# A new engine order, other PSUM banks and longer rings in the second attention of a fused two-layer block

## What was changed

The steady loop of the second attention has a new order on all four engines. TensorE computes a tile's scores ahead of the turn of an attention output rather than behind it, and turns contexts and inputs five tiles ahead of the tile whose scores are being computed. The projection, the attention's turn and the tail's even products use bank t; the context, input and norm turns use k, together with the first half of the mixing; the halves of the turned probabilities use y and m. Rings of context, input, keys and queries hold three tiles, values and normalised inputs four. Semaphores of the turned probabilities are split by half. The rounding behind the norm goes from GpSimd to ScalarE. Three more contexts and three more inputs are turned while expert outputs are added up, and tile 1 is projected there; ten filler products become six. In the tail the order is new on all engines, and the 16 hidden roundings, before eight on VectorE and eight on ScalarE, are shared as the string `ROUNDED_BY` says: seven on GpSimd (P), six on ScalarE (A), three on VectorE (D). No arithmetic is left out.

```diff
-        xn = sb("xn", [P, 3, D])
-        cT = sb("cT", [P, 2, 2, 2, S])
-        xT = sb("xT", [P, 2, P])
-        ksb = sb("ksb", [P, 2, 2, S])
-        q = sb("q", [P, 2, 2, S])
-        k4 = sb("k4", [P, 2, 2, G, S])
...
-        vals = sb("vals", [P, 3, 2, HP, 2, DH + 1])
+        xn = sb("xn", [P, 4, D])
+        cT = sb("cT", [P, 3, 2, 2, S])
+        xT = sb("xT", [P, 3, P])
+        ksb = sb("ksb", [P, 3, 2, S])
+        q = sb("q", [P, 3, 2, S])
+        k4 = sb("k4", [P, 3, 2, G, S])
...
+        vals = sb("vals", [P, 4, 2, HP, 2, DH + 1])
...
+        p_prob, p_mix, p_out = (p_y, p_m), (p_k, p_y), (p_t, p_y)
         (zeroed, ready, xn_ready, cT_done, xT_done, cT_ready, xT_ready, qkv_done, k_ready, q_ready, v_ready, k4_ready,
...
+
...
+                pool.wait_ge(g_fine, t // 2 + 1)
+                nc.gpsimd.tensor_scalar(hid[:, t, :], hid[:, t, :], fine2[:, t:t + 1], MAGIC,
+                                        ALU.mult, ALU.add).then_inc(g_pool_rounded, 1)
+
...
-                if t in (0, 1, 6):
-                    pool.wait_ge(rooted, t + 1)
-                    normalise(min(t, 2))
+                if t in (0, 1, 3, 5, 7):
+                    pool.wait_ge(rooted, (t + 1) // 2 + 1)
+                    normalise((t + 1) // 2)
                 if t == 10:
-                    spread_keys(0, 0)
+                    spread_keys(0)
...
-            for s in range(NT + 1):
+            spread_keys(1)
+            for s in range(NT):
+                if s >= 3:
+                    spread_keys(s - 1)
+                if exists(s + 5, NT):
+                    normalise(s + 5)
+                if exists(s - 5, NT):
+                    inverse_root(s - 5)
                 if exists(s - 3, NT):
                     add_bias(s - 3, (s - 3) % 2)
                 if exists(s - 5, NT):
-                    norm_round(s - 5, (s - 5) % 2)
-                    norm_back(s - 5)
-                if s == 1:
-                    spread_keys(1, 1)
-                if s == 1:
-                    normalise(3)
-                if s >= 1 and exists(s + 3, NT):
-                    normalise(s + 3)
-                if exists(s - 4, NT):
-                    inverse_root(s - 4)
-                    norm(s - 4, s % 2)
-                if s >= 2 and exists(s, NT):
-                    spread_keys(s, s % 2)
-            inverse_root(13)
-            add_bias(14, 0)
-            norm(13, 1)
-            norm_round(12, 0)
-            norm_back(12)
-            add_bias(15, 1)
+                    norm(s - 5)
+                if exists(s - 6, NT):
+                    norm_back(s - 6)
             add_bias_2(0)
-            inverse_root(14)
-            norm_round(13, 1)
-            norm_back(13)
-            norm(14, 0)
...
+            hidden_round(0)
+            hidden_back(0)
+            inverse_root(14)
             hidden_back(1)
+            norm(14)
+            hidden_back(2)
+            hidden_round(2)
+            hidden_round(4)
             inverse_root(15)
-            add_bias_2(4)
-            norm(15, 1)
-            norm_round(14, 0)
+            norm(15)
+            hidden_round(7)
             norm_back(14)
+            norm_back(15)
+            hidden_round(9)
+            hidden_back(3)
+            hidden_round(10)
+            hidden_round(12)
             add_bias_2(5)
...
             def turn_context(t):
-                wait(pe, prT_ready, 2 * t - 5)
                 wait(pe, cT_ready, t)
-                nc.tensor.transpose(p_t[:, 0:P], cs[:, t, :], ident[:]).then_inc(cT_done, 1)
-
-            def turn_input(t, tp):
+                if t > 2:
+                    pe.wait_ge(xT_ready, t)
+                wait(pe, att_ready, t - 6)
+                nc.tensor.transpose(p_k[:, 0:P], cs[:, t, :], ident[:]).then_inc(cT_done, 1)
+
...
-            def project(t, tp):
...
+            def project(t):
                 pe.wait_ge(cT_ready, t + 1)
                 pe.wait_ge(xT_ready, t + 1)
-                wait(pe, hT_ready, t - 4)
-                wait(pe, oT_ready, t - 2)
+                wait(pe, oT_ready, t - 4)
...
-            def probs_T(t, tp, j):
-
+            def probs_T(t, j):
+
+                pe.wait_ge(exped, t + 1)
                 if j == 0:
-                    pe.wait_ge(xT_ready, min(t + 3, NT))
                     wait(pe, att_ready, t)
                 else:
-                    pe.wait_ge(exped, t + 1)
-                    pe.wait_ge(cT_ready, min(t + 3, NT))
-                    wait(pe, prT_ready, 2 * t - 1)
+                    wait(pe, x_new, t - 1)
+                    wait(pe, hid_ready, t - 3)
...
-                    wait(pe, x_new, t)
-                    wait(pe, hid_ready, t - 3)
-                    wait(pe, att_ready, t)
+                    pe.wait_ge(prT_ready[0], t + 1)
+                else:
+                    pe.wait_ge(xT_ready, min(t + 7, NT))
+                    wait(pe, hT_ready, t - 2)
...
             def turn_attention(t, tp):
                 pe.wait_ge(att_ready, t + 1)
-                pe.wait_ge(k_ready, min(t + 3, NT))
-                pe.wait_ge(q_ready, min(t + 3, NT))
-                pe.wait_ge(v_ready, min(2 * t + 6, 2 * NT))
-                wait(pe, hT_ready, t - 2)
-                wait(pe, oT_ready, t)
-                nc.tensor.transpose(p_k[:, 0:P], att[:, tp].rearrange("p n h e -> p (n h e)"), ident[:]).then_inc(aT_done, 1)
-
-            def out_proj(t, tp):
-                pe.wait_ge(oT_ready, t + 1)
-                wait(pe, hid_ready, t - 2)
-                nc.tensor.matmul(p_y[:, 0:D], oT[:, tp, :], w_c[:, 3, :], start=True, stop=True).then_inc(y_done, 1)
-
-            def turn_norm(t, tp):
-                pe.wait_ge(hr_ready, t + 1)
-                pe.wait_ge(oT_ready, min(t + 3, NT))
                 pe.wait_ge(k_ready, min(t + 5, NT))
                 pe.wait_ge(q_ready, min(t + 5, NT))
                 pe.wait_ge(v_ready, min(2 * t + 10, 2 * NT))
+                wait(pe, oT_ready, t)
+                nc.tensor.transpose(p_t[:, 0:P], att[:, tp].rearrange("p n h e -> p (n h e)"), ident[:]).then_inc(aT_done, 1)
...
+                pe.wait_ge(prT_ready[1], min(t + 2, NT))
...
+            def turn_norm(t, tp):
+                pe.wait_ge(hr_ready, t + 1)
+                pe.wait_ge(xT_ready, min(t + 10, NT))
+                pe.wait_ge(att_ready, min(t + 3, NT))
...
-                pe.wait_ge(g_odd_rounded, j + 1)
+                wait(pe, g_rounded, rounded("D", 2 * j + 1))
+                wait(pe, g_act_rounded, rounded("A", 2 * j + 1))
+                wait(pe, g_pool_rounded, rounded("P", 2 * j + 1))
...
-                if s in (2, 4):
-                    turn_context(s // 2 - 1)
-                if s in (6, 9):
-                    turn_input(s // 3 - 2, s // 3 - 2)
+                if s in (2, 3, 4):
+                    turn_context(s - 2)
+                if s in (6, 8, 9):
+                    turn_input((s - 5) // 2)
                 if s == 8:
-                    project(0, 0)
+                    project(0)
                 if s in (10, 12):
                     turn_ternary(s // 2 - 5)
+                if s == 11:
+                    turn_context(3)
+                if s == 12:
+                    project(1)
+                if s == 13:
+                    turn_input(3)
+                if s == 14:
+                    turn_context(4)
+                if s == 15:
+                    turn_input(4)
             pe.wait_ge(x_summed, NT)
             pe.wait_ge(turn_ready, NT)
             pe.wait_ge(zeroed, 3)
-            for s in range(1, NT + 1):
-                if s == 3:
-                    pe.wait_ge(tern_out, 2)
+            pe.wait_ge(tern_out, 2)
+            for s in range(1, NT):
+                if exists(s + 1, NT):
+                    project(s + 1)
+                if exists(s - 6, NT):
+                    turn_norm(s - 6, s % 2)
+                if exists(s - 4, NT):
+                    out_proj(s - 4, s % 2)
                 if exists(s - 3, NT):
-                    mix(s - 3, (s - 3) % 2, 1)
-                    mix(s - 3, (s - 3) % 2, 0)
-                if s >= 2 and exists(s, NT):
-                    turn_context(s)
-                if exists(s - 3, NT):
-                    turn_attention(s - 3, (s - 3) % 2)
-                if s >= 2 and exists(s, NT):
-                    turn_input(s, s % 2)
+                    mix(s - 3, 1)
+                    mix(s - 3, 0)
                 if exists(s - 6, NT):
                     up(s - 6, s % 2)
                 if s == 2:
-                    pe.wait_ge(tern_out, 2)
-                    busy(nc, p_y[:, 0:P], ident[:], ident[:], 10)
-                if exists(s - 1, NT):
-                    scores(s - 1, (s - 1) % 2)
-                if exists(s - 5, NT):
-                    turn_norm(s - 5, (s - 5) % 2)
+                    busy(nc, p_m[:, 0:P], ident[:], ident[:], 6)
+                scores(s - 1)
```

(254 more changed lines are left out.)

161 lines of the change are left out of this document (77 added, 84 removed).

## What the kernel has to compute

```python
x = x + tanh(g_ffn[0]) * experts(layernorm(x))                    # end of layer one
# L1 attention: 16 heads of width 8, 32 sequences of 64 tokens
q = layernorm(x) @ wq_w.T + wq_b;  k = ctx @ wk_w.T + wk_b;  v = ctx @ wv_w.T + wv_b
probs = softmax(q k^T / sqrt(8))
x = x + tanh(g_xattn[1]) * ((probs @ v) @ wo_w.T + wo_b)
# L1 feed-forward: ternary weights, activations rounded to 8 bits a row
def act_quant(x):
    scale = 127.0 / clip(max(abs(x), axis=-1), EPS, None)
    return clip(round(x * scale), -128, 127), scale
h = gelu(qlinear(layernorm(x, gamma, beta), w1, b1))              # 128 -> 512
x = x + tanh(g_ffn[1]) * qlinear(h, w2, b2)                       # 512 -> 128
```

## Where the time went without the edit

| | |
|---|---|
| profiled execution, device time | 402.16 us |
| its span in the trace | 399.4 us |
| busy in the span: PE, DVE, ACT, POOL | 367.3, 324.1, 258.0, 221.4 us |
| granted TensorE clock, mean | 0.987 |
| ahead of the second attention's steps (adding up expert outputs), last of it | 261 to 284 us |
| steps of the second attention, first to last scores | 284.7 to 362.7 us |
| tail | 364 to 399.4 us |

### One profiled run, no edit

How to read it: one execution, slowest core, us unless ns; L and a number is a source line. 1 busy time by engine, 2 the same in 40 slices (tenths; PEclk the granted TensorE clock), 3 DMA queues, 4 the chain that set the end, 5 groups by cost and what they waited for, 6 DMA issues and landing times. The chain is left out here.

```text
span 399.4 us, 10554 instructions
## 1 busy us (share of the span) xinstructions
PE 367.3 (92%) x3596; PEld 270.0 (68%) x3609; DVE 324.1 (81%) x921; ACT 258.0 (65%) x514; POOL 221.4 (55%) x389
## 2 busy tenths in 40 slices
PE   7699989999999999999999999999998889886675
PEld 6356656666666767677746888878777777675454
DVE  2999999899889998987574788655578898887896
ACT  2477767787777777767665222344478777787784
POOL 3655569656666666663422000036848888886850
PEclk9999999999999999999999999999999999999689
DMA  6979999900000000000000000000000000000003
GB/s 163 260 144 133 123 129 129 87 2 1 2 2 2 2 2 2 1 2 2 3 2 0 2 0 0 2 1 2 2 2 2 2 5 2 2 2 2 1 15 93
DMA packets 61035, 13.27 MB, mean 33 GB/s; under 512 B 51108, under 2 KB 60344, under 8 KB 60984
## 3 DMA queue, kind: packets, MB, share of 16 engines
q1 hardware_dynamic: 60196, 12.37, 21.2%
q10 hardware_dynamic: 660, 0.23, 0.2%
q0 software_dynamic: 128, 0.00, 0.0%
HBM read 11.55 MB, written 1.05 MB: 32 GB/s over the span
## 5 line engine op out<-in xcount | busy, mean ns | idle before, releaser
L407 POOL TENSOR_TENSOR a_rn<-a_ssq,neghalf 128x8 f32<-128x8 f32 x48 | 79.0, 1653 | 23.3 <-DVE a_ssq L1019 18.7
L90 POOL TENSOR_TENSOR nrow<-mrow 128x2 f32<-128x2 f32 x32 | 6.3, 196 | 55.8 <-DVE mrow L86 55.5
L1019 DVE TENSOR_REDUCE a_ssq<-q_home 128x8 f32<-128x512 f32 x48 | 32.2, 673 | 5.4 <-ACT q_home L798 5.2
L501 PE MATMUL a_x<-wkv_a,a_kvT 128*128 128x512 f32 x64 | 34.5, 621 | 1.4 <-ACT a_kvT L791 1.0
L804 ACT ACTIVATE kv_home<-a_x,maskcol 128x512 f32<-128x512 f32 x32 | 21.9, 685 | 18.8 <-PE a_x L501 18.8
L1372 POOL TENSOR_TENSOR b_k<-b_ksb,quad 128x256 f32<-128x256 f32 x32 | 18.9, 612 | 11.1 <-ACT b_ksb L1730 11.1
L423 POOL TENSOR_TENSOR a_yr<-a_ymv,eps_row 128x1 f32<-128x1 f32 x16 | 3.0, 189 | 37.8 <-DVE a_ymv L1062 37.8
L1894 DVE TENSOR_REDUCE b_mx<-b_s 128x16 f32<-128x1024 f32 x16 | 19.6, 1225 | 4.9 <-PE b_s L1534 4.9
L1038 DVE TENSOR_REDUCE a_mx<-a_s 128x4 f32<-128x512 f32 x32 | 22.0, 686 | 2.0 <-PE a_s L527 1.9
L816 ACT ACTIVATE kv_home<-a_m,cols 128x512 f32<-128x512 f32 x32 | 22.0, 686 | 0.6 <-PE a_m L515 0.5
L546 PE MATMUL a_m<-kv_home,p_home 128*64 128x65 f32 x512 | 22.0, 228 | 0.3 <-ACT p_home L826 0.3
(11 more groups left out here) (300 smaller groups left out, 1142.8 us busy)
## 6 DMA issues: line engine op xcount, KB each, us to landing
w_gu<-in_L_ffn_Wg_dram SPq DMA_DIRECT2D x4, 512.0 KB, 9.4
w_gu<-in_L_ffn_Wu_dram SPq DMA_DIRECT2D x4, 512.0 KB, 11.4
w_d<-in_L_ffn_Wd_dram SPq DMA_DIRECT2D x8, 256.0 KB, 7.2
out_dram<-xs SPq DMA_DIRECT2D x8, 128.0 KB, 1.8
xs<-in_x_dram SPq DMA_DIRECT2D x1, 640.0 KB, 8.8
cs<-in_ctx_dram SPq DMA_DIRECT2D x1, 640.0 KB, 10.2
wkv_a<-in_L_xattn_Wkv_dram SPq DMA_DIRECT2D x2, 256.0 KB, 5.9
nat<-in_L_ffn_w_dram SPq DMA_DIRECT2D x2, 256.0 KB, 3.3
```

The source lines that it names most:

```text
L407: nc.gpsimd.tensor_tensor(rn[:, tp, i, :], ssq[:, tp, i, :], neghalf[:, 0:H0], ALU.pow)\
L501: nc.tensor.matmul(p_x[:], kvT[:, tp, b * 2 * S:(b + 1) * 2 * S], wkv_a[:, INNER:2 * INNER], start=True, stop=True).then_inc(vproj_done, 1)
L1019: nc.vector.tensor_reduce(ssq[:, tp, i, :], sq[:, i, :].rearrange("p (h d) -> p h d", h=H0), AX.X, ALU.add).then_inc(reduced, 1)
```

## Forecast, written ahead of the run

The prediction took VectorE's work, 4.67 us a step, to bound the second attention's steps. Sum: 402.0 - 3.9 (steps) + 2.5 (start) - 2.4 (tail) = 398.2 us, range 393.5 to 403.

## Timing with the edit

Change in run time: -1.2%.

The changed kernel takes 397.69 us (median of four runs, 397.01 to 400.3); in the same measurement the kernel before took 402.47 us (median of four runs, 401.05 to 405.05). The ratio is 0.9884, 95% interval 0.984 to 0.9929. The forecast was 398.2 us. The profiled execution after took 397.01 us with a span of 394.9 us.

A forecast was written before the change was run, and what follows sets the result against it.

The forecast's parts named there:

- The three terms: Second attention's steps 3.9 us less, its start net 2.5 us later, the stretch behind the last scores 2.4 us less.
- one reason, why the steps get shorter: Second attention: TensorE computes scores only after turning the attention, so VectorE's maximum waits for a chain started in its step.
- Fifteen steps of 4.9 us: Second attention, first to last scores: fifteen steps give 73.5 us instead of 77.4, 3.9 us less.
- The bound: VectorE's work in the second attention's full steps, 4.67 us a step; steps of 4.9 us were expected near it.
- The start: While expert outputs are added up: added turns and projection, less some 0.5 us from fewer filler products; net 2.5 us later.
- the 3 counted: Ahead of the first scores: six more turns at 0.33 us, 2 us, and a projection, 1 us.
- The tail: Behind the last scores: VectorE loses five of eight hidden roundings, 3 us, of which 2.4 us count as won.
- The norm rounding: In the second attention's steps: 0.37 us leaves GpSimd for ScalarE, which comes to about 4.5 us.
- The feared ring: One bank's series of projection, copies and attention's turn: at 5.4 us steps gain nothing, kernel 404.5 us; slower 0.13.

## Looking back

### Why the prediction was right

The forecast was 398.2 us and the kernel took 397.69. The three terms had the right signs, but that the sum comes within 0.5 us is in part luck: in the traces the steps gave 2.3 us more than forecast, while the tail gave 0.6 less and untouched code ahead took 0.8 more. And one reason, why the steps get shorter, was only half of it.

**Main cause, the steps.** A step is one tile's turn in the loop, taken from one shift (VectorE's subtraction of the row maximum) to the next. In it VectorE divides the mixed values by their sums (attend), reads the first feed-forward product (`up` on TensorE, `hidden` on VectorE), and takes the row maximum of the scores. Before the change VectorE could not read `up` until TensorE, behind VectorE's own attend, had turned the attention and the next input. In the trace VectorE stood 0.49 us there on average in the eight full steps, and a step lasted 5.32 us. The change puts both `up` and the scores ahead of the turn; that wait is gone (0.1 us in nine steps), and a step lasts 4.79 us, of which VectorE works 96%. Two edits show it. With `up` alone put behind the turn again in the changed kernel, a step takes 5.75 us and the kernel 409.72 us (before 402.5, changed 397.7); a part of this may come from the bank that `up` and the turned probabilities share in the new kernel. With the scores alone put back there, a step takes 5.56 us and the kernel 413.16 us. So each of the two must be ahead: nothing that VectorE needs before its row maximum may stand behind what waits for attend.

**What the prediction named.** It said that VectorE's row maximum waits for scores that stand behind the attention's turn. That is half of it. In the old kernel the row maximum did not wait for the scores in the full steps at all; `hidden`, ahead of it, waited for `up`. Only the scores moved ahead in the old kernel makes it slower: 411.12 us, steps of 5.80 us, because they then wait 0.7 us for keys that GpSimd spreads, and push `up` back further, so that `hidden` waits 1.2 us. By the code it is the new banks that let `up` go ahead: it used to share bank y with the mixed values that attend reads. No run has the new order with the old banks or rings, so which of them is needed is not shown. The Trainium skill, Perfetto Trace Analysis, section Optimization Strategy, says that a gap which repeats on the engine that should be saturated can mean too little SBUF or PSUM for the next tile. The trace agrees in that such a gap, 0.49 us a step in front of `hidden`, is gone with the new banks and rings; but with the same banks and rings and `up` behind the turn it was 1.0 us, so the room alone does not close it.

**Size of the steps' gain.** Fifteen steps of 4.9 us were forecast, 3.9 us saved. From first to last shift it is 77.6 us before and 71.4 after, 6.2 us saved. The bound was right, the distance kept from it was too large: a full step is 4.79 us at 4.6 us of VectorE work, and the fifteen average 4.76 us.

**The start.** Forecast 2.5 us later: 3 for the added turns and the projection, less 0.5 for fewer filler products. The first shift comes 2.6 us later, counted from the first turn of the stage ahead, near the 3 counted. The filler products (TensorE work without use, between the first and the second scores) stand behind it; they take 1.50 us instead of 2.40, which gives back 0.9. Even so the second shift comes another 1.2 us later behind the first, which was not counted: TensorE stands 1.82 us for the input of tile 5, which GpSimd normalises only behind its last root and a spread of keys. With that one normalisation done earlier the second shift comes 1.1 us sooner and the kernel takes 394.81 us instead of 397.69.

**The tail** (behind the last shift). Forecast 2.4 us shorter, measured 1.8 (35.1 to 33.3 us) in the two traces; the changed kernel's tail took up to 34.2 us in the traces of variants that left it alone, so this is not sharper than about 1 us. It was put down to VectorE losing five roundings, 3 us. That is in part so: VectorE works 28.3 us there before and 26.3 after. But with all roundings shared as before, and the new orders kept, the kernel takes 404.36 us, 5.5 to 6.7 us more than with GpSimd's share (without and with its longest run), and in its one trace the tail takes 38.0 us. There TensorE waits 4.4 us for ScalarE's roundings, 0.2 with GpSimd's share. ScalarE has taken over the norm roundings, and eight hidden roundings come on top; that this is what makes it late is a reading, for no run has the old share with the norm roundings back on GpSimd. In that trace the orders with the old share are also worse than the old tail (38.0 against 35.1 us), so the tail's new orders and GpSimd's share have to come together. The Trainium skill, Perfetto Trace Analysis, section Optimizing Scalar/DVE Operations, warns that moving work from VectorE to GpSimd might not help, since the two share a read port of SBUF. Here it helped: a 128 x 512 rounding takes 0.72 us on GpSimd and on ScalarE and 0.48 to 0.59 on VectorE, and GpSimd had the time (busy 17.7 of 33.3 us with seven roundings).

**The norm rounding.** Forecast as neutral for the steps, 0.37 us from GpSimd to ScalarE. Right: it takes 0.40 us on ScalarE, and with it back on GpSimd the 14 steps from second to last shift take 66.2 us against 66.1. GpSimd stands 0.6 us a step in front of its inverse root in the changed kernel, and the rounding fits in there.

**The feared ring.** The way to slower was the bank that carries projection, three copies and the attention's turn in series, at 5.4 us. It does not bind at 4.79: in nine steps TensorE's turn waited once, 0.3 us, for the values' copy out of that bank. How long the ring would be by itself was not measured.

### What to carry to other kernels

In a software-pipelined loop, look for the wait that repeats on the fullest engine, follow it to the instruction that must come first, and ask which of that engine's own results the other engine had to wait for before it got there: that ring, not the busy sum, can be the step. An instruction can leave such a ring only if the bank it writes is free of it, and all inputs of the next long operation have to leave it together; one alone moved ahead can cost more than it gives. When an order is changed, read the first steps too: a look-ahead that is free in the steady loop may be paid where it is filled.

### What the runs showed of the hardware

TensorE's granted clock goes from 1.00 to 0.50 (2.4 to 1.2 GHz) behind waits of under 2 us, and not each time. The filler products of the start (TensorE work without use, before the second scores) come behind a wait for the input of tile 5. Five traces have it:

| trace | wait ahead, us | filler products, us |
|---|---|---|
| changed kernel | 1.82 | 1.50 |
| scores behind the turn | 1.99 | 1.50 |
| `up` behind the turn | 1.82 | 2.48 |
| norm rounding on GpSimd | 1.83 | 2.77 |
| hidden roundings as before | 1.83 | 2.77 |

The same wait was followed by the lower level three times and not twice, so the length of this wait does not decide it. In the tail of the changed kernel the clock stands at 0.50 over ten microseconds, though TensorE is busy 3.7 of each 5. The kernel before has such a stretch in its tail too, so this is not new:

```profile
366.00:371.00 5.00, 3.71 (x29) 2.73 (x28) 4.45 (x14) 4.32 (x8) 3.08 (x9) 0.50 0.00 0
371.00:376.00 5.00, 3.73 (x28) 3.40 (x29) 3.59 (x11) 4.65 (x9) 3.11 (x8) 0.50 0.00 0
```

```profile
371.00:376.00 5.00, 3.40 (x33) 2.04 (x29) 3.87 (x13) 5.00 (x9) 4.76 (x13) 0.56 0.01 2
376.00:381.00 5.00, 4.33 (x21) 3.69 (x21) 4.97 (x16) 2.87 (x5) 4.66 (x10) 0.50 0.00 0
```

What the slower level costs shows in the tail's turns: in the changed kernel the first eight take 1.91 us and a later eight 1.06:

```profile
373.28 1.91 PE L1616 MATMUL b_s<-ident,b_hid 128*128 128x128 f32 x8
...
380.33 1.06 PE L1616 MATMUL b_s<-ident,b_hid 128*128 128x128 f32 x8
```
